# Waiting for a stage's last stores in the next stage, and another order in the opening of the third GEMM

### What is the reference?

```python
def _L0_xattn_ref(q, k, v, Wq, bq, Wk, bk, Wv, bv, interference, amp, Wo, bo):
    ...
    qh, kh, vh = (interfere(qh), interfere(kh), interfere(vh))
    scores = jnp.einsum('bhqdm,bhkdm->bhqkm', qh, kh) / math.sqrt(dk)
    weights = jax.nn.softmax(scores, axis=3)
    out = jnp.einsum('bhqkm,bhkdm->bhqdm', weights, vh)
    ...
    return out @ Wo.T + bo

def _L0_ffn_ref(x, W, bias, A, Bf, coeffs, scales):
    out = jnp.einsum('bsd,od->bso', x, W) + bias
    xa = jnp.einsum('bsd,erd->ebsr', x, A)
    w = coeffs * scales
    upd = jnp.einsum('ebsr,eor,e->bso', xa, Bf, w)
    return out + upd
...
x = x + jnp.tanh(g_xattn[0]) * _L0_xattn_ref(_layernorm(x, axis=-1), ctx_4096, ctx_4096, ...)
x = x + jnp.tanh(g_ffn[0]) * _L0_ffn_ref(_layernorm(x, axis=-1), ...)
x = x + jnp.tanh(g_xattn[1]) * _L1_xattn_ref(_layernorm(x, axis=-1), ctx_4096, ...)
x = x + jnp.tanh(g_ffn[1]) * _L1_ffn_ref(_layernorm(x, axis=-1), ...)
```

### What was edited?

The waits for the last stores of four stages move into the next stage (for the queries, into the stage after the next). Their semaphores are kept out of the stage's clearing. Tiles are laid out anew, so that what is still being stored is not written over early. The bias load of the first attention is issued one step later. In the third GEMM, low-rank products 2 and 3 stand before the wait for the first tile's turned rows, and products 4 to 7 stand before steps 1 to 4 (before: products 2 to 7 before steps 0 to 5); the low parts of weight blocks 6 and 7 are made by VectorE.

```diff
+def later(e, nc, name):
+    e.later.append(nc.alloc_semaphore(name=name))
+    return e.later[-1]
...
-        self.lo_done = sem(f"{name}_lo_done")
+        self.lo_done = [sem(f"{name}_lo_done"), sem(f"{name}_lo_last")]
...
-    def split_lo(self, pool, r):
-        pool.wait_ge(self.hi_done, r + 1)
-        pool.tensor_tensor(self.lo[:, r, :], self.raw[:, r, :], self.hi[:, r, :].bitcast(F32),
-                           ALU.subtract).then_inc(self.lo_done, 1)
+    def split_lo(self, eng, r):
+        eng.wait_ge(self.hi_done, r + 1)
+        eng.tensor_tensor(self.lo[:, r, :], self.raw[:, r, :], self.hi[:, r, :].bitcast(F32),
+                          ALU.subtract).then_inc(self.lo_done[r // 6], 1)
     def ready(self, pe, r):
-        pe.wait_ge(self.lo_done, r + 1)
+        pe.wait_ge(self.lo_done[r // 6], r % 6 + 1)
...
@@ project_q
             sp.wait_ge(unit_out, 16)
-            for k in range(2):
-                sp.wait_ge(q_out[k], 64 * (G // 2) + START)
@@ project_kv
             sp.wait_ge(k_out, 160 * G + START)
-            for k in range(2):
-                sp.wait_ge(v_out[k], 16 * G + START)
@@ attention0
-            sp.dma_start(gbias[:], e.i["bo0"].partition_broadcast(P)).then_inc(bias_in, 16)
+            for k in range(2):
+                sp.wait_ge(e.q_out[k], 64 * (B // 4) + START)
+                sp.wait_ge(e.v_out[k], 16 * (B // 2 - 1) + START)
...
             def load_weights(s):
+                if s == -15:
+                    sp.dma_start(gbias[:], e.i["bo0"].partition_broadcast(P)).then_inc(bias_in, 16)
+                if s == -12:
+                    for k in range(2):
+                        sp.wait_ge(e.v_out[k], 16 * (B // 2) + START)
...
-            for k in range(2):
-                sp.wait_ge(out_sem[k], 16 * (B // 2) + START)
@@ ffn0_project1
+            for k in range(2):
+                sp.wait_ge(e.x1_out[k], 16 * (B // 2 - 1) + START)
             load_x(0, 0, 0)
...
+            for k in range(2):
+                sp.wait_ge(e.x1_out[k], 16 * (B // 2) + START)
             load_ctx(0, 0, 0)
...
-            for k in range(2):
-                sp.wait_ge(x_out[k], 16 * (B // 2) + START)
-                sp.wait_ge(v_out[k], 16 * (B // 2) + START)
-                sp.wait_ge(qk_out[0][k], 16 * (B // 2) + START)
-                sp.wait_ge(qk_out[1][k], 16 * (B // 2) + START)
...
-            for r in range(3, NC):
+            for r in range(3, 6):
                 w.split_lo(pool, r)
...
             for r in range(3, NC):
                 w.add(dve, r)
+            for r in range(6, NC):
+                w.split_lo(dve, r)
...
+                    if isinstance(t, int) and t + h == 0:
+                        w.product(pe, 2)
+                        w.product(pe, 3)
                     if h == 0:
                         pe.wait_ge(xlo, done(t))
...
-                        if opening and c + 2 < NC:
-                            w.product(pe, c + 2)
+                        if opening and 0 < c < NC - 3:
+                            w.product(pe, c + 3)
@@ attend1_select
             begin(sp, *x3_out, *xt_out)
+            for k in range(8):
+                sp.wait_ge(e.f0_out[k], 16 * (B // 2 - 1) + START)
...
+                if s == -15:
+                    for k in range(8):
+                        sp.wait_ge(e.f0_out[k], 16 * (B // 2) + START)
```

More of the change, by code:

```diff
@@ L263, in project_q @@
         xt = [sb("q_xt_hi", [P, 2, NC, 2 * P], F32R), sb("q_xt_lo", [P, 2, NC, 2 * P], F32R)]
-        out = [sb("q_out_hi", [P, 2, 2, NC, P], F32R), sb("q_out_lo", [P, 2, 2, NC, P], F32R)]
         tb = ps("q_tb", [P, 4, 512]); qb = ps("q_qb", [P, 4, 512])
@@ L270, in project_q @@
         mm = sem("q_mm"); qhi = sem("q_qhi"); qlo = sem("q_qlo")
-        q_out = [sem(f"q_q_out{s}") for s in range(2)]
+        q_out = e.q_out = [later(e, nc, f"q_q_out{s}") for s in range(2)]
         rep_mask = sb("rep_mask", [P, P]); perm = sb("perm", [P, P])
@@ L275, in project_q @@
         bvr = sb("bvr", [P, NC, P]); graw = sb("graw", [P, 4]); unit = sb("unit", [P, D])
+        out = [sb("q_out_hi", [P, 2, 2, NC, P], F32R), sb("q_out_lo", [P, 2, 2, NC, P], F32R)]
         pb, pv = qb[:, 0, :], qb[:, 2:4, :]
@@ L472, in project_kv @@
         khi = sem("kv_khi"); klo = sem("kv_klo"); vmm = sem("kv_vmm"); vdone = sem("kv_vdone")
-        k_out = sem("kv_k_out"); v_out = [sem(f"kv_v_out{s}") for s in range(2)]
+        k_out = e.k_out = later(e, nc, "kv_k_out"); v_out = e.v_out = [later(e, nc, f"kv_v_out{s}") for s in range(2)]
         block = ctx.enter_context(nc.Block())
@@ L671, in ffn0_project1 @@
         shared = sb("f0_shared", [P, 8, D])
+        banks = ps("f0_banks", [P, 8, 512])
+        w = LowRankWeight(nc, ctx, e, "f0", e.i["WfT0"], shared, banks[:, 4:8, :])
         qk = [shared[:, 2 * j:2 * j + 2, :] for j in range(2)]
@@ L677, in ffn0_project1 @@
         xn = sb("p1_xn", [P, 2, D]); cin = sb("p1_cin", [P, 2, D]); vout = sb("p1_v", [P, 2, NC, P])
-        banks = ps("f0_banks", [P, 8, 512])
         tb, gb, pb, vb = banks[:, 0:2, :], banks[:, 2:4, :], banks[:, 4:6, :], banks[:, 6:8, :]
-        w = LowRankWeight(nc, ctx, e, "f0", e.i["WfT0"], shared, banks[:, 4:8, :])
         w_in = sem("p1_w_in"); scaled = sem("p1_scaled"); bias_in = sem("f0_bias_in")
@@ L686, in ffn0_project1 @@
         vmm = sem("p1_vmm"); vdone = sem("p1_vdone")
-        x_out = [sem(f"f0_x_out{k}") for k in range(2)]; v_out = [sem(f"p1_v_out{k}") for k in range(2)]
-        qk_out = [[sem(f"p1_{c}_out{k}") for k in range(2)] for c in "qk"]
+        x_out = [later(e, nc, f"f0_x_out{k}") for k in range(2)]; v_out = [later(e, nc, f"p1_v_out{k}") for k in range(2)]
+        qk_out = [[later(e, nc, f"p1_{c}_out{k}") for k in range(2)] for c in "qk"]
+        e.f0_out = [*x_out, *v_out, *qk_out[0], *qk_out[1]]
         block = ctx.enter_context(nc.Block())
@@ L913, in attend1_select @@
         sb, ps, sem = scope(nc, ctx)
+        mark = sb("a_mark", [P, 1]); power = sb("se_power", [P, 1]); minus = sb("se_minus", [P, 1])
+        band = sb("a_band", [P, KEYS]); order = sb("a_order", [P, KEYS + QT])
+        seen = sb("se_seen", [P, NCL]); ones = sb("se_ones", [P, 1])
         qs = sb("a_qs", [P, 2, DPAD])
@@ L917, in attend1_select @@
         vpad = sb("a_vpad", [P, 2, NT1, 4, HD + 1])
-        band = sb("a_band", [P, KEYS]); order = sb("a_order", [P, KEYS + QT])
-        mark = sb("a_mark", [P, 1])
         sm = sb("a_sm", [P, 3, 16, KEYS])
@@ L934, in attend1_select @@
         negm = sb("se_negm", [P, 2]); rstd = sb("se_rstd", [P, 2]); nmr = sb("se_nmr", [P, 2])
-        power = sb("se_power", [P, 1]); minus = sb("se_minus", [P, 1]); dmark = sb("se_dmark", [P, 1])
+        dmark = sb("se_dmark", [P, 1])
         low = sb("se_low", [P, 2, 2]); ex = sb("se_ex", [P, 2, NCL]); total = sb("se_total", [P, 1]); share = sb("se_share", [P, 1])
-        hits = sb("se_hits", [P, NCL]); seen = sb("se_seen", [P, NCL]); any_ = sb("se_any", [P, 1])
-        ones = sb("se_ones", [P, 1]); sel = sb("se_sel", [NCL, P])
+        hits = sb("se_hits", [P, NCL]); any_ = sb("se_any", [P, 1])
+        sel = sb("se_sel", [NCL, P])
         s_bank = ps("a_s_bank", [P, 2, 512]); t_bank = ps("a_t_bank", [P, 2, 512])
@@ L1367, in attention0 @@
         x_in = [sem(f"wo_x_in{k}") for k in range(2)]; based = sem("wo_based"); summed = sem("wo_summed")
-        out_sem = [sem(f"wo_out{k}") for k in range(2)]
+        out_sem = e.x1_out = [later(e, nc, f"wo_out{k}") for k in range(2)]
         lr_in = sem("f0_lr_in"); lr_scaled = sem("f0_lr_scaled"); ce = sb("f0_ce", [P, 3, 2])
@@ L1759, in attend1_select_ffn1 @@
         sb, ps, sem = scope(nc, ctx)
+        ctx.sems.extend(e.later)
         raw = sb("f1_raw", [P, NC, D])
@@ L1770, in program @@
     e = Env()
-    e.i = ins
+    e.i, e.later = ins, []
     dram = lambda name, shape, dt=F32: nc.dram_tensor(name, shape, dt).ap()
```

### Where does the old version spend its time?

The page is one execution under the profiler, slowest core; times in us unless marked ns, Lnnn a source line. Parts: engine busy times, 40 slices in busy tenths (PEclk is TensorE's granted clock), DMA queues, the critical chain, the costliest instruction groups (busy, mean ns, idle before and its releaser), DMA issues. The chain is left out here.

```text
span 2136.4 us, 50519 instructions
## 1 busy us (share of the span) xinstructions
PE 1973.0 (92%) x20126; PEld 1595.4 (75%) x20126; DVE 1058.9 (50%) x1858; ACT 657.7 (31%) x1114; POOL 391.4 (18%) x350
## 2 busy tenths in 40 slices
PE   7999799999995999999998899999599999986998
PEld 7999689999993777777776477777376767764887
DVE  5444231221112555555553455553788778854443
ACT  3222221111101443444443111112366666652000
POOL 0000000000005311111010300000565555630000
PEclk9999899999996999999999899999799999986999
DMA  4332444333347544455442345454755444413442
GB/s 152 119 118 98 180 139 182 127 136 117 122 155 299 200 179 183 181 217 208 184 162 72 142 168 187 179 186 157 208 152 146 130 131 126 137 71 129 147 142 85
DMA packets 149433, 328.67 MB, mean 154 GB/s; under 512 B 56432, under 2 KB 82672, under 8 KB 141104
## 3 DMA queue, kind: packets, MB, share of 16 engines
q1 hardware_dynamic: 147344, 326.04, 43.3%
q10 hardware_dynamic: 1952, 0.60, 0.1%
HBM read 200.25 MB, written 125.83 MB: 153 GB/s over the span
## 5 line engine op out<-in xcount | busy, mean ns | idle before, releaser
L1532 ACT ACTIVATE a_pt<-a_st_bank 128x1024 f32<-128x1024 f32 x128 | 131.2, 1025 | 268.5 <-PE a_st_bank L1578 268.5
L1070 POOL TENSOR_TENSOR a_sm<-a_sm,a_nmax 113x1024 f32<-113x1024 f32 x84 | 159.7, 1908 | 96.3 <-DVE a_nmax L1123 96.3
L1478 DVE TENSOR_REDUCE a_nmax<-a_s_bank 128x8 f32<-128x1024 f32 x128 | 156.6, 1223 | 27.5 <-PE a_s_bank L1566 21.0
L205 PE MATMUL kv_banks<-kv_ct_hi,wk_hi 128*128 128x256 f32 x512 | 146.2, 286 | 2.9 <-DVE wk_lo L147 2.9
L205 PE MATMUL q_qb<-q_xt_hi,wq_hi 128*128 128x256 f32 x512 | 145.5, 284 | 2.8 <-DVE wq_lo L147 2.8
L205 PE MATMUL kv_banks<-kv_ct_hi,wk_lo 128*128 128x256 f32 x512 | 145.6, 284 | 0.0
L205 PE MATMUL kv_banks<-kv_ct_lo,wk_hi 128*128 128x256 f32 x512 | 145.6, 284 | 0.0
L205 PE MATMUL q_qb<-q_xt_hi,wq_lo 128*128 128x256 f32 x512 | 144.9, 283 | 0.0
L205 PE MATMUL q_qb<-q_xt_lo,wq_hi 128*128 128x256 f32 x512 | 144.9, 283 | 0.0
L1248 PE MATMUL a_s_bank<-a_ks,a_qs 64*49 64x256 f32 x1344 | 96.9, 404 | 33.3 <-DMA a_ks<-k 13.2
L1117 DVE TENSOR_TENSOR a_sm<-a_s_bank,a_band 113x1024 f32<-113x1024 f32 x84 | 102.7, 1222 | 27.9 <-PE a_s_bank L1248 26.6
(11 more groups left out here) (209 smaller groups left out, 4587.0 us busy)
## 6 DMA issues: line engine op xcount, KB each, us to landing
a_qs<-q SPq DMA_DIRECT2D x32, 1024.0 KB, 5.5
a_ks<-k SPq DMA_DIRECT2D x32, 1024.0 KB, 7.2
k<-kv_raw SPq DMA_DIRECT2D x32, 512.0 KB
f_xin<-x SPq DMA_DIRECT2D x32, 512.0 KB, 4.5
a_vraw<-v SPq DMA_DIRECT2D x32, 304.0 KB
q_xin<-in_x SPq DMA_DIRECT2D x16, 512.0 KB, 6.3
q<-q_out_lo SPq DMA_DIRECT2D x16, 512.0 KB, 3.6
q<-q_out_hi SPq DMA_DIRECT2D x16, 512.0 KB, 4.2
```

What stands on the lines that cost most here:

```text
L205: m = pe.matmul(out, a(x, c), b(y, c), start=(i + j == 0), stop=(len(terms) * j + i == n - 1))
L1070: pool.tensor_tensor(sm[live, k], sm[live, k], nmax[live, k, :].unsqueeze(2).to_broadcast([LIVE, 16, KEYS]), ALU.add).then_inc(shifted, 1)
L1478: dve.tensor_reduce(to, s_bank[:].rearrange("p b (h x) -> p b h x", h=4), X, ALU.max, negate=True).then_inc(maxed, 1)
L1532: act.activation(pt[:, s % 2], st_bank[:].rearrange("p b (h x) -> p (b h) x", h=4), ACT.Exp).then_inc(expd, 1)
```

### How fast was the old version?

| what | value |
|---|---|
| time, median of 3 | 2137.4 us |
| the profiled execution's own time | 2138.3 us |
| its span | 2136.4 us |
| TensorE matmul busy | 1973.0 us (92%) |
| VectorE busy | 1058.9 us (50%) |
| ScalarE busy | 657.7 us (31%) |
| GpSimd busy | 391.4 us (18%) |
| mean granted TensorE clock | 0.958 of full speed |
| longest single waits of TensorE | 14.6, 14.2, 13.2 us, the first loads of three stages |

### What was predicted before the run?

TensorE, 92% busy, was taken to bound the kernel. From 2137.4 us, 10.5 for stage ends and 7 for the third GEMM's opening were subtracted, giving 2119.9, said as 2120 us, range 2113 to 2129.

### Did it help?

New time over old: 0.9885, so faster.

In the first comparison the changed kernel took 2112.35 us, median of 4 runs (2107.69 to 2119.43), against 2136.82 us before: ratio 0.9885, 95% interval 0.9851 to 0.9918. In a second one it took 2114.34 us against 2139.23: 0.9882 (0.9866 to 0.9898), or 25.2 us. The first median lies 0.65 us under the forecast range and the second inside it; what has to be explained is that 25 us went where 17.5 were forecast.

The account below looks back on a forecast made before the run.

Parts of the forecast that it names:

- four stage ends: Where four stages end, no longer waiting for the last stores saves 3 + 2.3 + 2.3 + 2.9 = 10.5 us.
- the opening of the third GEMM: At the third GEMM's start, filled idle time and no clock fall give 7.3 us, counted as 7.
- queueing behind 2 MB of stores: After the first stage, weight loads queue behind the stores, so 3 us are counted instead of 4.
- Products 2 and 3 ahead of the wait: In the third GEMM's opening they fill a 5.22 us gap without the clock's fall: 4.4 + 2.9 = 7.3 us.
- Low parts 6 and 7 on VectorE: In the third GEMM's opening the 3.16 us wait shrinks by 2 at most; new small waits take about as much back.
- costs: One more slice at clock 0.7 (about 13 us), queueing eating nearly all gains: near 2146 us; chance of slower 0.02.

Follow-up runs that it names:

- The kernel with late bias: The changed kernel with the scaling of the first attention's bias put behind the third maximum on VectorE: 0.9874 (0.9859 to 0.9889) of the kernel before.

### Why was the prediction wrong?

The forecast was 17.5 us less: 10.5 at four stage ends and 7 in the opening of the third GEMM. The kernel got 25.2 us faster (ratio 0.9882, 0.9866 to 0.9898). Its main cause is TensorE's waiting that went: about 10 us at four stage starts, and 9 to 10 us of waiting and half-clock work in the opening of the third GEMM; 3 to 5 us more came from a matmul rate that the new tile places raised. The step that failed is what the sum put at nothing: the new tile places (3 to 5 us), which it left out, and the move of two low parts to VectorE (about 2.5 us), whose gain it let new waits take back.

- *Stage ends, 10.5 us: the sum right, two of its terms not.* The claim was that the next stage's loads start sooner by the landing of a store, less some queueing behind 2 MB of stores after the first stage: 3 us behind the queries, 2.3 behind the values, 2.3 behind the first attention and 2.9 behind the third GEMM. In the trace of the first comparison TensorE's gaps there shrank by 3.0, 4.3, 2.1 and 2.3 us; in the trace of the second comparison they sum to 36.5 us instead of 48.1, 11.6 less. Behind the queries the sync engine gained 3.5 us, not the 4 counted, and queueing took 0.5 and not 1. Behind the values 2.5 us are an earlier issue of the first loads, and 1.8 us a shorter time from the issue of the first keys to the first scores (7.18 us instead of 8.96). The bias load of the first attention now stands behind these loads and no longer ahead of them; that this is the reason is argued, as no run moved the load alone. The same move had a cost that was not seen: the late bias holds the first maximum back, and the wait for it rose from 1.4 to 2.7 us; with its scaling moved behind three maxima it was 1.4 again. Net that leaves 10.3 us. That this is so near 10.5 is partly luck, since a gain and a cost that had no term partly cancel.
- *Products 2 and 3 ahead of the wait, 7.3 us: right.* Done alone in the old kernel it gave 7.9 us (0.9963, 0.9950 to 0.9976), of which the trace shows 6.5 in the stage. TensorE stood 5.22 us and then ran eight matmuls in 6.49 us instead of 3.59; moved forward, sixteen take 7.13 us with 0.26 us ahead of them, and the granted clock of the stretch rises from 0.72 (a mix of the levels 1.2 and 2.4 GHz) to 1.00. The Trainium skill, "TensorE: Matmul & The Clock Gate", section "HAM oscillation — how this bites in real kernels", describes the same pair, a gap and then work at half the clock; the 6.49 against 3.59 us agree.
- *Low parts 6 and 7 on VectorE, counted as nothing: too low.* The forecast let the wait for the last low part shrink by 2 us at most and new small waits take that back. Alone the move shortened the stage by 2.5 us, and both moves together by 9.4 (0.9955, 9.6 us) where 7 had been counted. The wait did shrink by 1.8 us, from 3.2 to 1.4, and there are new waits of 1.2 us for the sums, but these come with the products that moved. What the forecast missed is that the shorter wait also spares a fall of the clock: in the 8 us behind it the granted clock was 0.80 before and is 1.00 after, and the next transposes take 1.04 us instead of 1.91. With this move alone it was 1.00 too, and with the products' move alone 0.80.
- *New tile places, no term at all.* The forecast left the reordered allocations out of its sum. They changed the distance between the weights that TensorE streams and the rows that it loads, and with it the spacing of the third GEMM's 768 matmuls from 233.2 to 228.4 ns. A pad of 1504 bytes alone gave the old kernel the same 228.4 ns and 5.1 us (0.9976, 0.9964 to 0.9988); a pad of 32 bytes took it away from the new one (233.0 ns, stage 308.3 to 311.8 us, about 3 us by ratios whose intervals overlap).

The sum of what was measured is 10.3 + 9.6 + 3 to 5 = 23 to 25 us, against 25.2. The first median missed the range by 0.65 us and the second, 2114.34 us, lies in it, so the miss itself is within the spread of the runs; the 7 to 8 us of gain that were not forecast are not. The range was drawn for costs, not for gains that the diff doesn't name.

Open: the opening alone gave 9.6 us and everything but the opening 19.4, 29.0 in all, against 25.2 for the whole, each with some 3 us to either side; the difference could not be assigned to a stage. The second attention, in the kernels where nothing was added to it, lasts 430 to 436.5 us in the traces, so single spans are no finer than that. And the mechanism of the address effect is not known, only its dependence.

### What carries over to other kernels?

Waiting for a stage's last stores in the next stage is worth about the landing of the store (here 2 to 4 us less waiting of TensorE for each end). Look also at the order of the first loads behind it: here a load that was issued later became a new wait of 1.3 us. Before crediting a reordering in a busy GEMM, compare the spacing of its matmuls in the steady part before and after: an allocation that moved can change it by 2 to 3%, and a pad of some bytes in front of one operand tells whether it did. A wait of TensorE costs more than its length when the clock falls behind it, so price both.

### What did the runs show of the hardware?

A matmul of 512 float32r columns with its own weight load started every 226.7 to 228.4 ns when the two operands' start addresses in a partition differed by a multiple of 512 bytes, in three GEMMs, and every 229.5 to 233.3 ns at remainders of 32, 64, 128 and 480. With 256 columns a difference of 32 bytes was the faster (118.3 ns for queries and keys against 119.9 and 120.0). The kernel with late bias, both of these arranged, took 2103.35 us, 0.9843 (0.9824 to 0.9861), against 0.9882 for the changed kernel. Whether 512 is the period is not settled: the first attention's output product, put at a multiple of 512, came from 233.3 to 230.3 ns only.

The Trainium skill, "TensorE: Matmul & The Clock Gate", section "Step-by-step: what each phase is for", gives TensorE two independent read ports and says that loading the next weights doesn't take read bandwidth from the running matmul. In these runs the rate did depend on where the loaded operand lies beside the streamed one, 227.0 against 233.3 ns for the values at differences of 0 and 32 bytes. Whether it is the reading that slows down, no run shows.
